# Attention weights transposed by two DMAs per unit, one for each half of the keys

**Profiler page.** The page is one execution under the profiler, slowest core; times in us unless marked ns, Lnnn a source line. Parts: engine busy times, 40 slices in busy tenths (PEclk is TensorE's granted clock), DMA queues, the critical chain, the costliest instruction groups (busy, mean ns, idle before and its releaser), DMA issues. The chain is left out here.

```text
span 1296.5 us, 27756 instructions
## 1 busy us (share of the span) xinstructions
PE 1033.0 (80%) x9983; PEld 622.5 (48%) x9983; DVE 1002.9 (77%) x2226; ACT 801.3 (62%) x1455; POOL 553.6 (43%) x1387
## 2 busy tenths in 40 slices
PE   4888588979898897899888988887886389999700
PEld 2555334445454444454444544444444267888500
DVE  5667898988898897889878988888782677666743
ACT  0444578878787786788777887877773034555200
POOL 9153300343343343434433444344334165554476
PEclk9977799999999999999989999999896689999855
DMA  4000079999999999999999999999999035555344
GB/s 163 9 1 1 1 137 185 195 172 177 180 182 183 172 179 169 179 179 174 169 187 175 175 183 187 187 168 170 162 177 247 6 112 148 163 162 155 103 130 125
DMA packets 569083, 192.16 MB, mean 148 GB/s; under 512 B 540163, under 2 KB 558979, under 8 KB 568692
## 3 DMA queue, kind: packets, MB, share of 16 engines
q1 hardware_dynamic: 558418, 167.05, 72.2%
q0 software_dynamic: 9712, 20.95, 6.3%
q10 hardware_dynamic: 818, 2.39, 0.5%
HBM read 39.16 MB, written 16.96 MB: 43 GB/s over the span
## 5 line engine op out<-in xcount | busy, mean ns | idle before, releaser
L680 DVE TENSOR_REDUCE hmax<-banks 128x1 f32<-128x512 f32 x1024 | 653.2, 683 | 91.5 <-PE banks L406 88.2
L1077 ACT ACTIVATE words<-banks,nbias,sq 128x1024 uint8<-128x1024 f32 x512 | 614.9, 1205 | 167.5 <-DMA pT<-words 97.1
L406 PE MATMUL banks<-arena 128*128 128x512 bf16 x2048 | 564.0, 393 | 32.7 <-DVE hmax L680 23.7
L426 PE MATMUL banks<-arena,pT 128*128 128x16 bf16 x4096 | 231.1, 170 | 88.5 <-DMA pT<-words 88.3
L406 PEld LDWEIGHTS banks<-arena 128*128 128x128 bf16 x2048 | 166.0, 99 | 255.8 <-DVE hmax L680 166.0
L426 PEld LDWEIGHTS banks<-arena,pT 128*128 128x128 f16 x4096 | 211.2, 96 | 134.9 <-DMA pT<-words 113.9
L429 PE MATMUL banks<-v_corr,minus_offset 128*128 128x16 f16 x2048 | 202.2, 169 | 0.0
L429 PEld LDWEIGHTS banks<-v_corr,minus_offset 128*128 128x128 f16 x2048 | 167.5, 97 | 52.3 <-issue 5.4
L1213 POOL TENSOR_TENSOR nb_t<-umax,neg_sq 128x2 f32<-128x2 f32 x128 | 25.2, 197 | 312.1 <-DVE umax L685 282.6
L1323 POOL DMA_INDIRECT pT<-x_norm,v_corr x95 | 93.7, 987 | 68.4 <-PE banks L514 60.5
L1130 ACT ACTIVATE words<-words 128x128 f32<-128x128 f32 x111 | 34.3, 309 | 128.1 <-DVE words L954 128.1
(11 more groups left out here) (261 smaller groups left out, 1166.7 us busy)
## 6 DMA issues: line engine op xcount, KB each, us to landing
arena<-in_experts SPq DMA_DIRECT2D x33, 384.0 KB, 6.2
y_rows<-words SPq DMA_DIRECT2D x95, 128.0 KB, 1.8
pT<-words SPq DMA_TRANSPOSE x256, 5.0
x2T<-in_ctxT ACTq DMA_DIRECT2D x1, 2048.0 KB, 9.7
x_sb<-in_x SPq DMA_DIRECT2D x1, 2048.0 KB, 14.5
x_norm<-xn SPq DMA_DIRECT2D x16, 128.0 KB, 2.6
out_y<-x_sb SPq DMA_DIRECT2D x16, 128.0 KB, 2.5
pT<-x_norm,v_corr POOLq DMA_INDIRECT x95, 3.1
```

What stands on the lines that cost most here:

```text
L406: return nc.tensor.matmul(out, qT[:, t, h, :], kT[:, h // 2, k0:k0 + 512], start=True, stop=True)
L426: ins = nc.tensor.matmul(bank(7)[:, cols], pT[:, u % NB, kt, :], v_int[:, kt, cols], start=(kt == 0), stop=(kt == NT - 1))
L680: nc.vector.tensor_reduce(hmax[:, u % MR, m:m + 1], bank(j % 2), AX.X, ALU.max).then_inc(max_out, 1)
L1077: nc.scalar.activation(bytes_of[:, u % NW, half * (T // 2):(half + 1) * (T // 2), 0:1], banks[:, b0:b0 + 2, :].rearrange("p m (n o) -> p ( ...
```

**Old kernel.**

| | before |
|---|---|
| time, median of 3 runs | 1296.46 us |
| the profiled execution | 1297.78 us, span 1296.5 us |
| TensorE busy, matmul | 1033.0 us (80%) |
| VectorE busy | 1002.9 us (77%) |
| ScalarE busy | 801.3 us (62%) |
| GpSimd busy | 553.6 us (43%) |
| queue of SyncE, share of 16 DMA engines | 72.2% of the span, 167.05 MB |
| DMA transposes | 256, median 5.0 us from issue to landing |
| mean granted clock of TensorE | 0.908 |

**Task.**

```python
q = _fq_sym(q, axis=-1)
k = _fq_sym(k, axis=-1)
v = _fq_sym(v, axis=2)
attn = jnp.einsum('bhqd,bhkd->bhqk', q, k)
attn = jax.nn.softmax(attn.astype(jnp.float32), axis=-1)
attn = _fq_unsigned(attn, axis=-1)
out = jnp.einsum('bhqk,bhkd->bhqd', attn, v)
out = jnp.transpose(out, (0, 2, 1, 3)).reshape(B, N, C)
return out @ Wp + bp
```

**Patch.** Each unit has two DMA transposes, each of 1024 keys (128 x 1024 words) in place of one of 2048. The first is issued when the first exponential is done, the second when the second is. Each half has its own four semaphores: the first half of the product and the exponential of the first half wait for the first transpose alone, the others for the second. SyncE's wait for the product four units back now comes ahead of its waits for the exponentials. Waits for all transposes name both halves.

```diff
@@ -249,7 +249,7 @@
 
         max_mm, max_out, max_unit, bias_half, bias_out = sem("max_mm"), sem("max_out"), sem("max_unit"), sem("bias_half"), sem("bias_out")
         exp_mm, exp_out, heads_mm = sem("exp_mm"), sem("exp_out"), sem("heads_mm")
-        p_turned = [sem(f"p_turned{n}") for n in range(NB)]
+        p_turned = [[sem(f"p_turned{n}_{half}") for half in range(2)] for n in range(NB)]
         total_out, inverse_out, scale_out, heads_out_ok = sem("total_out"), sem("inverse_out"), sem("scale_out"), sem("heads_out_ok")
 
         fillers = sem("fillers")
...
@@ -420,7 +420,7 @@
         def tensor_heads(u, half):
             t, h = divmod(u, H)
             cols = slice(h * HD, (h + 1) * HD)
-            pe.wait_ge(p_turned[u % NB], 16 * (u // NB + 1))
+            pe.wait_ge(p_turned[u % NB][half], 16 * (u // NB + 1))
             pe.wait_ge(heads_out_ok, t)
             for kt in range(half * NT // 2, (half + 1) * NT // 2):
                 ins = nc.tensor.matmul(bank(7)[:, cols], pT[:, u % NB, kt, :], v_int[:, kt, cols],
...
@@ -500,7 +500,8 @@
             pe.wait_ge(max_out, 4 * U)
             pe.wait_ge(exp_out, 2 * U)
             for n in range(NB):
-                pe.wait_ge(p_turned[n], 16 * (U // NB))
+                pe.wait_ge(p_turned[n][0], 16 * (U // NB))
+                pe.wait_ge(p_turned[n][1], 16 * (U // NB))
             pe.wait_ge(heads_out_ok, NT)
             expert_of = {}
 
...
@@ -937,7 +938,8 @@
         def vector_experts(slot):
             dve.wait_ge(exp_out, 2 * U)
             for n in range(NB):
-                dve.wait_ge(p_turned[n], 16 * (U // NB))
+                dve.wait_ge(p_turned[n][0], 16 * (U // NB))
+                dve.wait_ge(p_turned[n][1], 16 * (U // NB))
             dve.wait_ge(heads_mm, U)
             vstep(nc.vector.tensor_scalar(half_gate[:], gates[:, 1:2], 0.5, None, ALU.mult))
 
...
@@ -1073,7 +1075,7 @@
             act.wait_ge(exp_mm, j + 1)
             act.wait_ge(bias_out, u // 2 + 1)
             if u >= NW:
-                act.wait_ge(p_turned[(u - NW) % NB], 16 * ((u - NW) // NB + 1))
+                act.wait_ge(p_turned[(u - NW) % NB][half], 16 * ((u - NW) // NB + 1))
             nc.scalar.activation(bytes_of[:, u % NW, half * (T // 2):(half + 1) * (T // 2), 0:1],
                                  banks[:, b0:b0 + 2, :].rearrange("p m (n o) -> p (m n) o", o=1), ACT.Exp,
                                  bias=nbias[:, u % MR:u % MR + 1], scale=sq[:, t, h:h + 1],
...
@@ -1114,7 +1116,8 @@
 
         def scalar_experts(slot):
             for n in range(NB):
-                act.wait_ge(p_turned[n], 16 * (U // NB))
+                act.wait_ge(p_turned[n][0], 16 * (U // NB))
+                act.wait_ge(p_turned[n][1], 16 * (U // NB))
             act.wait_ge(heads_mm, U)
 
             def copy_rows(j):
...
@@ -1361,10 +1364,13 @@
             for i in range(U + LAG_V):
                 a, v = i - LAG_X, i - LAG_V
                 if 0 <= a < U:
-                    sp.wait_ge(exp_out, 2 * a + 2)
                     if a >= NB:
                         sp.wait_ge(heads_mm, a - NB + 1)
-                    nc.sync.dma_start_transpose(pT[:, a % NB, :, :], word_f16[:, a % NW, :]).then_inc(p_turned[a % NB], 16)
+                    for half in range(2):
+                        sp.wait_ge(exp_out, 2 * a + half + 1)
+                        nc.sync.dma_start_transpose(pT[:, a % NB, half * NT // 2:(half + 1) * NT // 2, :],
+                                                    word_f16[:, a % NW, half * T // 2:(half + 1) * T // 2]
+                                                    ).then_inc(p_turned[a % NB][half], 16)
                     over = a // H
                     if over > 0 and a % 4 in (1, 3) and a % H > LAG_X and asked <= E and (asked + 1) * FE * 4 <= over * H * P * 2:
                         sp.wait_ge(exp_mm, 2 * over * H)
```

**Effect.** Slower: a run takes 1.3% more time than it did.

| | before | after |
|---|---|---|
| time, median of the runs side by side (4 each) | 1296.16 us | 1311.01 us |
| ratio, 95% interval | | 1.0126, 1.0093 to 1.016 |
| span of the profiled execution | 1296.5 us | 1310.3 us |
| first to last exponential started | 168.4 to 983.0 us | 168.3 to 995.2 us |
| mean granted clock of TensorE | 0.908 | 0.899 |

The change made the kernel 1.3% slower; 1267 us, faster, was forecast. Of the 13.8 us that the span grew, 12.3 us lie between the first and the last exponential (995.2 - 168.3 against 983.0 - 168.4), so in attention.

A forecast was written before the change was run, and what follows sets the result against it. It took VectorE's maximum pass to pace attention, with no engine full and waits behind late transposes. Of at most 74 us saved it counted 40%, 30 us, with added issues free, giving 1267 us, between 1228 and 1325.

The forecast's parts named there:

- VectorE's idle time as the echo of late transposes: In attention, VectorE's 83.7 us idle on score matmuls is one delay with TensorE's and ScalarE's waits for late transposes.
- the ceiling: VectorE's 83.7 us of idle time from 150 to 950 us is about the most that any gain could reach.
- Sooner landing: Each half transpose should land at least 1.2 us sooner after its exponential than a whole one, median 5.0 us after issue.
- the many short waits: Of ScalarE's 62 waits for transposes, the many short ones go entirely and long ones lose 1.2 us or more.
- The early start of the first half: The first half's transpose starts 1.4 us earlier, after the first exponential.
- Halves the issue of 2.33 us: On SyncE, a transpose of half the size takes half of the 2.33 us that issuing a whole one takes.
- Up to 0.7 us more a unit is free: SyncE is taken 2.33 us of each 3.04 us unit, so 256 added issues fit in up to 0.7 us a unit.
- The gain of 30 us: 40% of at most 74 us saved at ScalarE's waits, since VectorE's idling has other causes too and long stalls stay.
- The other side: Strongest slower case: a half costs SyncE say 1.7 us, 3.4 a unit against 3.19, so about 1350 us; slower 0.28.

**Why the prediction was wrong.**

**What was measured, and the main cause.** Splitting each transpose made the kernel 1.26% slower (1296.16 to 1311.01 us). The cause is SyncE's time to issue: one DMA transpose of 2048 keys holds its queue 2.33 us at the median, one of 1024 keys 1.33 us and one of 512 keys 1.27 us. Two halves held it 764 us over attention in place of 653. It then issued almost without a pause: for 503 of 512 halves the exponential was done before SyncE had ended the instruction ahead, against 104 of 256 transposes before. At 2.70 us a unit at the least it could hardly catch up with engines that go at 2.92 us a unit in even stretches; before, 72 of 255 units had followed the last in less than 2.70 us. Transposes had followed their exponential at once in 156 of 256 units; now 5 of 256 first halves did, and the median lag was 2.9 us. TensorE's loads of the transposed attention weights waited 133.3 us in place of 113.9, and the score matmuls that VectorE waits for stand behind these loads. Two runs show that the queue's time is the cause. With whole transposes, and 0.55 us of satisfied waits behind each, which takes SyncE as long in total as two halves do, the kernel lost 3.65% (why more than with halves stays open). With four quarters it took 1907.79 us, with SyncE issuing back to back and the DMA engines busy only 56% of attention.

**VectorE's idle time as the echo of late transposes: right.** The forecast took the 83.7 us that VectorE idled as all that could be won, and saw it as the echo of late transposes. No run tested the ceiling, but the echo held: with the change VectorE idled 12.0 us more, and attention grew 12.3 us. With whole transposes and only SyncE's time added, it was 32.8 and 35.5 us; with whole transposes and the expert weights loaded behind attention, it idled 43.1 us less (45.1 against 88.2), and attention shrank by 42.6 us (772.0 against 814.6).

**Sooner landing: right from the issue, wrong from the exponential.** Each half landed 3.6 us after its issue, 1.4 us sooner than a whole one, as forecast. But the forecast counted from the exponential, as if the issue followed it at once. With a lag of 2.9 us in front, a second half landed later after its exponential (6.8 us at the median of the landings that the trace has) than a whole transpose had (5.6 us). Nor did the many short waits go: from 150 to 950 us ScalarE waited for transposes 77 times, 90.1 us in all, against 62 times and 90.3 us before. The early start of the first half went the same way: with both halves held back until the second exponential, the kernel lost 1.79% (1.48 to 2.1) against 1.26% (0.93 to 1.6) with the early start, and attention differed by 1.3 us.

**"Halves the issue of 2.33 us": the cost that was mis-sized.** The forecast took the cost as proportional to size and scaled a median of issues that ran from 1.45 to 6.64 us for one and the same size. Half of 2.33 is 1.17 us; a half took 1.33. The trace of the kernel before had a warning in it: the quickest whole issue was 1.45 us, so there could be a floor of unknown size under the median. The forecast used this floor only in its case for a slower kernel. The quickest half took 1.23 us and the quickest quarter 1.19 us. So nearly all of the quickest issue's time comes with each transfer, however few its bytes. The page "DMA: Bandwidth & Descriptors" of the Trainium skill, section "Where the ~2 µs actually goes" under "Anatomy of one DMA", puts about 50 ns on the sequencer's dispatch and calls descriptor generation small; it describes a DMA issued from GpSimd. For these transposes from SyncE the measurement decides: 1.2 us or more in each issue.

**"Up to 0.7 us more a unit is free": the step that failed.** The forecast put the added issues at nothing because the queue was taken 2.33 us of each 3.04. That was an average over a queue that is busy in bursts. The added time was 0.43 us a unit (764.1 - 652.9 over 256), inside the allowance; it kept the queue behind nearly all through attention, and attention grew by 12 us instead of shrinking. With whole transposes 0.55 us more behind each cost 35.5 us. A stall behind a transfer of expert weights shows one place where the room had been used: three units of transposes took 11.03 us with whole ones and 13.18 us with halves, and before the change SyncE had 1.41 us to spare behind them, after it none. With the even stretch ahead and a store, 16 units took 51.73 us before and 52.68 us after.

**The gain of 30 us: not seen by itself.** Whole transposes with SyncE taken equally long lost 3.65%, halves lost 1.26%; so something about the halves gave back about 2.4% (31 us), if the two costs of the queue are alike. Shorter landings are the likely source, but that comparison is only argued: the added waits stood elsewhere in the queue than the second issue does.

**The other side: right in kind, wrong in size.** The forecast's way to slower was an issue of 1.7 us a half and 1350 us. The issue was 1.33 us, so that a unit's two halves could follow the last unit's in 2.70 us, under the average pace of 3.2, and the loss was 15 us and not 54.

**Where the loss falls: open.** With the transfers of expert weights moved behind attention the loss was 6.4 us by the medians (1259.89 to 1266.32 us), with intervals that touch (0.9759 to 0.9796 and 0.979 to 0.9867 of the kernel before). It may be smaller there, and it isn't shown to vanish: the second halves were still issued 2.83 us late at the median. In the kernels with the transfers, TensorE's granted clock over attention went from 0.96 to 0.95 of full speed and a score matmul from 393 to 397 ns; what part of the loss that is, no run separates.

**What to carry to other kernels.**

Before splitting a DMA, read what one issue costs its queue at the least, not at the median, and charge that whole amount to every added transfer: a transfer of half the bytes can hold the queue nearly as long as one of all of them (here 1.23 us against 1.45 at the least). An early start helps only if the queue stands idle when the data are ready (here it bought 1.3 us of attention, with the queue 2.9 us behind); compare the start of the issues with the end of what they wait for. Room in an issuing queue can't be counted on average: here 0.43 us a unit out of an average room of 0.7 us was enough to keep the queue behind nearly all through attention.

**What the runs showed of the hardware.**

- The time of a DMA transpose on SyncE hardly depends on its size up to 128 x 1024 16-bit words: median 1.267 us for 512 columns, 1.325 us for 1024, and 2.332 us for 2048 in the traced kernels (minimum 1.19, 1.23 and 1.45 us).
- From issue to landing it took 2.5, 3.6 and 5.0 us at the median for the three sizes.
- Satisfied waits on a queue are not free: eighteen of them behind a transpose raised the pause before the next issue, where nothing else was waited for, from 0.09 to 0.65 us.
- With attention paced by SyncE (quarters), TensorE idled more and its granted clock was 0.70 there on average, against 0.95 to 0.98 in the middle of attention before. A score matmul took 521 ns on average in place of 393. It wasn't the bound, so this does not explain the time.
